# Moving the split of q and the token mixing of the feed-forward to GpSimd, and taking one key tile per visit in the attention with score bits

## The chip, the cores and the metric

One core of a Trainium2 chip runs the whole kernel. The metric is device time in microseconds (us) of one launch. The engines are TensorE (PE in the profile; PEld is its weight load), VectorE (DVE), ScalarE (ACT), GpSimd (POOL), and SyncE (SP), which here issues nearly all the DMAs.

## What is computed

The input is 8 batches of 512 tokens with 128 channels, in float32. Eight residual blocks follow one another, each on a layer-normalised input: attention with rotary embedding, feed-forward, attention with "score bits", feed-forward, plain attention, mixture of experts, ALiBi attention, mixture of experts. Every attention has 16 heads of 8 channels. Cut to what the change touches:

```python
def ffn(x, W_r, W_k, W_v, mu_r, mu_k):
    x_prev = concatenate([zeros, x[:, :-1]], axis=1)      # the token before
    xr = mu_r * x + (1 - mu_r) * x_prev                   # token mixing
    xk = mu_k * x + (1 - mu_k) * x_prev
    r = sigmoid(xr @ W_r.T)
    k = square(relu(xk @ W_k.T))
    return r * (k @ W_v.T)

def attention_with_bits(x):                               # causal
    scores = alpha * tanh(q @ k.T / beta) + hamming_and_transform_terms(x)
    return softmax(scores) @ v @ W_out.T
```

## The kernel before

**Runs, groups and ticks.** The attention of one batch in one layer is a run; there are 32 runs: rope for batches 0 to 3, bits for 0 to 3, flat for 0 to 3, the same three for batches 4 to 7, then ALiBi for all 8. A run has 4 groups of 4 heads, a group has 16 score tiles (4 key tiles of 128 by 4 heads), and each engine's program is written out tick by tick, one score tile a tick, 2048 ticks in all. Each engine executes its own list in order; semaphores alone couple them.

**One tick.** TensorE makes a tile for the row maximum of a later group (or, in bits runs, a tile of the bit terms) in one of 4 PSUM banks of `ps_max`, then a score tile in one of 3 banks of `ps_st` (L810, L807; L1245 and L1247 for the bits and the mask). VectorE reduces the maximum tiles (L1951), or in bits runs adds the bit terms to the tanh (L1974). ScalarE takes the exp out of the score bank (L1431); in bits runs it takes the tanh there and the exp in place later (L1446). Bits and ALiBi are causal, so the tiles of key tiles 0, 1, 2, 3 are 512, 384, 256 and 128 columns wide. q and k are float32 numbers split into three bfloat16 parts, so that a bfloat16 product of stacked parts keeps the precision.

**Products with V.** `times_v` (L1288) multiplies the probabilities with V in float32. It takes `PV_KT = 2` key tiles at a visit: for group G at ticks 16G + 14 (tiles 0 and 1) and 16G + 22 (tiles 2 and 3). The first visit waits until VectorE has transposed the output of the group before (`o_read`, at tick 16G + 7 of VectorE's list).

**Side work.** The layer norms, projections, feed-forwards and expert layers that feed later runs are chains of stages (`CHAINS`), spread over windows of some 62 ticks (`side_windows`, `STEPS`): a stage's generator yields the step at which its next instruction enters the engine's list. The chain with the first feed-forward and the projection for the bits attention lies in runs 1 to 4 and 13 to 16, that with the second feed-forward and the projection for the flat attention in runs 5 to 8 and 17 to 20, that for rope in runs 9 to 12, those for ALiBi in runs 21 to 28; the split of q stands about 70 to 85% into the window. Side products use the same 4 banks as the maximum tiles. The expert layers have a second list beside the first.

**The split.** `split` writes a value as three bfloat16 parts with four instructions: copy to bfloat16, subtract, copy, subtract. GpSimd splits k (`split_k`, L1493 to L1499), VectorE splits q (`split_q`, L1636 to L1645); then SyncE writes both parts to DRAM (`write_parts`, L863 and L867), and later loads the stacks of each group from there (L930, L935). VectorE also splits `hs`, the tanh of the bits, into the same buffer as the parts of q, 8 times.

**The feed-forward.** The mixing is folded into four weight matrices in setup (L374 to L379); TensorE then makes each product in two passes, of the current and of the previous token (L1106 and L1107 for k; L1113 and L1114, four pairs, for r). ScalarE takes relu and tanh, GpSimd squares (L1535), TensorE multiplies with W_v (L1120), VectorE finishes.

**Setup and start.** Setup runs on all engines with GpSimd splitting a bias row (L335 to L341); then the chain of batch 0 runs alone up to its first stacks.

## Time and profile before

| | us |
|---|---|
| median of 3 runs | 2242.65 (2241.96 to 2244.97) |
| the profiled execution | 2236.99 |
| its span, first to last instruction | 2235.2 |
| TensorE's mean granted clock over the span | 0.923 |

The profiled execution is one run of the program with the profiler on; all rows below are from it, and times count from its span's start. A clock of 1.0 is 2.4 GHz, 0.5 is 1.2 GHz. Matmuls are pipelined, so their busy times overlap; register, branch and semaphore instructions are not counted as busy. fp32 products appear as two instructions each.

### The profile page before, as it was taken

How to read it: one execution, taken by the hardware profiler on the slowest of the kernel's cores; microseconds unless marked ns; L12 is line 12 of the kernel's file. 1: busy time of each engine (PE TensorE's matmuls, PEld its weight loads, DVE VectorE, ACT ScalarE, POOL GpSimd, SP SyncE). 2: the span in 40 equal slices, each digit the busy share in tenths (PEclk: the TensorE clock that was granted, in tenths of full speed). 3: DMA queues.
4: the chain of work that ended last, by engine and by line, in shares of the span. 5: the costliest groups of instructions: out<-in, count | busy, mean ns of one | idle time of the engine just before them, and what ended most of it. 6: DMA issues, size and time to landing. Idle time of an engine off the chain costs nothing.

```text
span 2235.2 us, 44908 instructions
## 1 busy us (share of the span) xinstructions
PE 1868.8 (84%) x16093; PEld 828.4 (37%) x16093; DVE 1701.8 (76%) x4085; ACT 1272.1 (57%) x2893; POOL 409.7 (18%) x520
## 2 busy tenths in 40 slices
PE   1699898888898889888888888898889889888874
PEld 0133333344343223232333444333334445555542
DVE  6798886777788888877767778887877658787752
ACT  0255567788565555545558888565555436554440
POOL 4111112211111111121322211111111221122212
PEclk9699999899899999999999999999999889998985
DMA  1321233343112121212123332121212212322100
GB/s 54 91 70 42 58 89 102 91 109 84 41 41 62 59 69 50 69 47 54 48 74 103 101 94 75 48 59 58 62 54 80 72 45 80 91 85 61 56 23 12
DMA packets 126630, 148.81 MB, mean 67 GB/s; under 512 B 42487, under 2 KB 103074, under 8 KB 126406
## 3 DMA queue, kind: packets, MB, share of 16 engines
q1 hardware_dynamic: 123360, 142.99, 22.1%
q0 software_dynamic: 1344, 2.08, 0.5%
q8 instruction: 128, 2.10, 0.4%
q10 hardware_dynamic: 1704, 0.87, 0.2%
q14 instruction: 94, 0.77, 0.1%
HBM read 101.65 MB, written 43.71 MB: 65 GB/s over the span
## 4 chain that ended last, share of the span: by engine, by line
PE 45%; DVE 30%; issue 9%; ACT 6%; DMA 4%; POOL 3%; SPq 1%; POOLq 0%; ACTq 0%; DVEq 0%
PE n_ps_o L1288 13%; DVE n_neg_max L1951 13%; PE n_ps_st L810 5%; PE n_ps_max L810 5%; PE n_ps_max L1030 3%; PE n_ps_max L807 3%; ACT n_probs L1431 3%; DVE n_probs L1974 2%; DVE n_o_t L1986 2%; PE n_ps_max L1245 2%; DVE n_stats L1619 2%; PE n_ps_st L807 2%; ACT n_probs L1446 1%; PE n_ps_max L1020 1%; PE n_ps_max L1084 1%
## 5 line engine op out<-in xcount | busy, mean ns | idle before, releaser
L1431 ACT ACTIVATE n_probs<-n_ps_st 128x512 f32<-128x512 f32 (+3 forms) x2048 | 1009.0, 525 | 791.9 <-PE n_ps_st L810 334.0
L1951 DVE TENSOR_REDUCE n_neg_max<-n_ps_max 128x1 f32<-128x512 f32 x1376 | 887.0, 667 | 277.6 <-PE n_ps_max L810 100.4
L810 PE MATMUL n_ps_st<-w_q_ring,w_k_ring 98*128 98x512 bf16 (+7 forms) x1536 | 502.5, 337 | 17.2 <-ACT n_probs L1431 14.1
L1288 PE MATMUL n_ps_o<-n_probs,w_vx 128*9 128x512 f32 (+3 forms) x4096 | 450.4, 561 | 0.4 <-ACT n_probs L1431 0.4
L810 PE MATMUL n_ps_max<-w_k_ring,w_q_ring 96*128 96x512 bf16 (+3 forms) x1024 | 347.1, 357 | 56.1 <-DVE n_neg_max L1951 23.3
L1974 DVE SCALAR_TENSOR_TENSOR n_probs<-n_probs,w_alpha,n_ps_max 128x256 f32<-128x256 f32 (+3 forms) x512 | 263.2, 535 | 100.2 <-PE n_ps_max L1247 69.1
L1446 ACT ACTIVATE n_probs<-n_probs 128x256 f32<-128x256 f32 (+3 forms) x512 | 255.0, 502 | 1.4 <-DVE n_probs L1974 1.1
L807 PE MATMUL n_ps_max<-w_k_ring,w_q_ring 96*32 96x512 bf16 x2048 | 218.8, 403 | 25.4 <-DVE n_neg_max L1951 12.5
L807 PE MATMUL n_ps_st<-w_q_ring,w_k_ring 98*32 98x512 bf16 x2048 | 214.4, 398 | 1.1 <-ACT n_probs L1446 1.1
L810 PEld LDWEIGHTS n_ps_st<-w_q_ring,w_k_ring 98*128 98x128 bf16 (+1 forms) x1536 | 154.1, 101 | 155.8 <-ACT n_probs L1431 63.8
L810 PEld LDWEIGHTS n_ps_max<-w_k_ring,w_q_ring 96*128 96x128 bf16 x1024 | 102.2, 100 | 258.1 <-DVE n_neg_max L1951 98.3
L1245 PE MATMUL n_ps_max<-n_hq_ring,n_hk_stack 117*128 117x256 bf16 (+3 forms) x512 | 157.7, 312 | 42.2 <-DVE n_probs L1974 25.5
L1478 POOL TENSOR_TENSOR n_ve<-n_mv,w_eps 128x4 f32<-128x4 f32 x80 | 16.0, 200 | 941.4 <-DVE n_mv L1624 798.1
L1288 PEld LDWEIGHTS n_ps_o<-n_probs,w_vx 128*9 128x9 f32 x4096 | 96.0, 94 | 227.6 <-issue 182.9
L1247 PE MATMUL n_ps_max<-w_mask_kq,w_ident_bf 128*128 128x128 bf16 x512 | 114.9, 228 | 0.0
L807 PEld LDWEIGHTS n_ps_max<-w_k_ring,w_q_ring 96*32 96x32 bf16 x2048 | 61.3, 98 | 138.6 <-DVE n_neg_max L1951 60.8
L1273 PE MATMUL n_ps_st<-w_mask_kq,w_ident_bf 128*128 128x128 bf16 x512 | 111.9, 225 | 0.0
L1221 PE MATMUL n_ps_max<-w_mask_qk,w_ident_bf 128*128 128x128 bf16 x512 | 102.2, 225 | 0.0
L1245 PEld LDWEIGHTS n_ps_max<-n_hq_ring,n_hk_stack 117*128 117x128 bf16 x512 | 50.4, 98 | 131.0 <-DVE n_probs L1974 76.1
L1986 DVE STREAM_TRANSPOSE n_o_t<-n_ps_o 128x512 f32<-128x512 f32 x128 | 90.4, 706 | 8.0 <-PE n_ps_o L1288 8.0
L1493 POOL CAST n_k_parts<-n_k 128x512 bf16<-128x512 f32 (+1 forms) x40 | 24.7, 618 | 374.8 <-ACT n_k L1360 176.0
L1020 PE MATMUL n_ps_max<-w_ident,n_xn 128*128 128x128 f32 x256 | 44.6, 301 | 53.1 <-DVE n_xn L1630 48.8
(290 smaller groups left out, 2156.8 us busy)
## 6 DMA issues: line engine op xcount, KB each, us to landing
w_q_ring<-q_scratch SPq DMA_DIRECT2D x384, 96.0 KB
w_k_ring<-k_scratch SPq DMA_DIRECT2D x96, 288.0 KB
n_hq_ring<-u_scratch SPq DMA_DIRECT2D x96, 156.0 KB
k_scratch<-n_k_parts SPq DMA_DIRECT2D x32, 384.0 KB, 3.7
q_scratch<-n_q_parts SPq DMA_DIRECT2D x32, 384.0 KB, 2.6
w_k_ring<-k_scratch SPq DMA_DIRECT2D x96, 96.0 KB
u_scratch<-n_k_parts SPq DMA_DIRECT2D x8, 288.0 KB
u_scratch<-n_k_parts SPq DMA_DIRECT2D x24, 96.0 KB
```

The source lines that it names most:

```text
L807: last = nc.tensor.matmul(out[32 * u:32 * u + 32], stack[:, 4 * t + u, 32 * j:32 * j + 32], moving, start=True, stop=stop)
L810: return nc.tensor.matmul(out, stack[:, j, P * t:P * t + P], moving, start=True, stop=stop)
L1221: last = nc.tensor.matmul(out[:, keys - P:keys], w.ident_bf[:], w.mask_qk[:], start=False, stop=True)
L1245: nc.tensor.matmul(out, hk_stack[:, n % 2, q0:q0 + P], hq_ring[:, G % HQ_RING, T * j + q0:T * j + T], start=True, stop=False)
L1247: nc.tensor.matmul(out[:, 0:P], w.ident_bf[:], w.mask_kq[:], start=False, stop=True).then_inc(ring_full, 1)
L1273: last = nc.tensor.matmul(out[:, 0:P], w.ident_bf[:], w.mask_kq[:], start=False, stop=True)
L1288: last = nc.tensor.matmul(ps_o[32 * j:32 * j + HD + 1, q0:T], vx[:, r % V_RING, k, GH * g + j, :], probs[(16 * G + GH * k + j) % P_RING][: ...
L1431: return nc.scalar.activation(probs[e % P_RING][:, 0:n], ps_st[:, e % SB, 0:n], function)
L1446: nc.scalar.activation(probs[e % P_RING][:, 0:n], probs[e % P_RING][:, 0:n], ACT.Exp).then_inc(exp_done, 1)
L1951: v.tensor_reduce(neg_max[:, n % 2, qt, heads[0]:heads[-1] + 1], ps_max[:, r % RB, 0:keys * len(heads)].rearrange("p (j k) -> p j k", k=keys),
L1974: v.scalar_tensor_tensor(out=probs[e % P_RING][:, 0:n], in0=probs[e % P_RING][:, 0:n], scalar=w.alpha[:, 0:1], in1=ps_max[:, r % RB, 0:n], ...
L1986: v.transpose(o_t[:].rearrange("p b e -> p (b e)"), ps_o[:]).then_inc(o_read, 1)
```

## The change

Three things. The split of q moves from VectorE's list to GpSimd's, behind the split of k; its write on SyncE moves to later steps. The feed-forward no longer uses mixed weights: GpSimd computes x - x_prev, and mu * (x - x_prev) + x_prev for each of the two mu, in five instructions, and TensorE makes each product in one pass, the one for r first; the six instructions of setup go, and the raw weights and mu are loaded for good. In bits runs `times_v` takes one key tile at a visit, at ticks 16G + 10, 14, 18 and 22. The stages get more steps (a feed-forward 12 instead of 6), and so do the windows' paces; `hs`, which was held for the split of q, waits for its own memset instead. Not shown: some 25 readers of PSUM banks move by 0.2 of a step to the front (`yield 1` becomes `yield 0.8`), and the parts of the bits are written to DRAM at step 20.5 instead of 18.

```diff
-    for n in ("wr_cur", "wr_prev", "wk_cur", "wk_prev"):
-        w[n] = sb(n, [P, D])
+    load("w_r", [P, D], d.W_rT)
+    load("w_k", [P, D], d.W_kT)
+    load("mu_r", [P, 1], col(d.mu_r))
+    load("mu_k", [P, 1], col(d.mu_k))
...
-                v.tensor_scalar(om[:, 0:1], mu_r[:], -1.0, 1.0, ALU.mult, ALU.add)
-                link(v.tensor_scalar(om[:, 1:2], mu_k[:], -1.0, 1.0, ALU.mult, ALU.add))
-                v.tensor_scalar(w.wr_cur[:], w_r[:], mu_r[:, 0:1], None, ALU.mult)
-                v.tensor_scalar(w.wk_cur[:], w_k[:], mu_k[:, 0:1], None, ALU.mult)
-                v.tensor_scalar(w.wr_prev[:], w_r[:], om[:, 0:1], None, ALU.mult)
-                v.tensor_scalar(w.wk_prev[:], w_k[:], om[:, 1:2], None, ALU.mult)
                 v.reciprocal(w.inv_beta[:], w.beta[:])
...
-STEPS = {"load": 3, "ln": XN_AT + 4, "rope": 15, "bits": 19, "flat": 11, "alibi": 12, "post": 2, "post_flat": 8,
-         "ffn": 6, "store": 1, "moe": 14, "prep": 6, "fetch": 1, "gate": 22, "expert": 17}
+STEPS = {"load": 3, "ln": XN_AT + 4, "rope": 17, "bits": 22, "flat": 13, "alibi": 13, "post": 2, "post_flat": 8,
+         "ffn": 12, "store": 1, "moe": 14, "prep": 6, "fetch": 1, "gate": 22, "expert": 17}
-         "alibi": (0, 1.5, 3), "post": (0,), "post_flat": (2, 4), "ffn": (0, 1.5, 4), "moe": (0, 7, 9),
+         "alibi": (0, 1.5, 3), "post": (0,), "post_flat": (2, 4), "ffn": (4.4, 6.6, 10), "moe": (0, 7, 9),
...
-    pv_at = {16 * G + 4 * (kt + PV_KT - 1) + PV_LAG: (G, kt) for G in range(NG) for kt in range(0, TT, PV_KT)}
+    def visit(G):
+
+        return 1 if kind_of(G) == "bits" else PV_KT
+
+    pv_at = {16 * G + 4 * (kt + visit(G) - 1) + PV_LAG: (G, kt) for G in range(NG) for kt in range(0, TT, visit(G))}
...
-                    yield from write_parts(s, a, (11, 13))
+                    yield from write_parts(s, a, (9, 14))
-                    yield from write_parts(s, a, (8, 10) if kinds[a] == "alibi" else (8, 9))
+                    yield from write_parts(s, a, (8, 12))
...
-                    yield 17
+                    yield 20
...
                 def ffn(s, f):
                     n = no.ffn[s, f]
-                    yield 0
-                    pe.wait_ge(c.xnT, no.ln[s, 2 * f + 1] + 1)
-                    ps_c = claim(("ffn", s, f, 0), c.relu, n + 1)
-                    nc.tensor.matmul(ps_c[:], w.wk_cur[:], cur, start=True, stop=False)
-                    nc.tensor.matmul(ps_c[:], w.wk_prev[:], xnT[:, 0:T], start=False, stop=True
-                                     ).then_inc(c.ffn_ps, 1)
-                    yield 1.5
-                    ps_c = claim(("ffn", s, f, 1), c.tanh_r, n + 1)
+                    yield 4.4
+                    pe.wait_ge(c.mixed, 5 * n + 3)
+                    ps_c = claim(("ffn", s, f, 0), c.tanh_r, n + 1)
                     for t in range(TT):
-                        out = ps_c[:, P * t:P * t + P]
-                        nc.tensor.matmul(out, tok(t), w.wr_cur[:], start=True, stop=False)
-                        last = nc.tensor.matmul(out, xnT[:, P * t:P * t + P], w.wr_prev[:], start=False, stop=True)
+                        last = nc.tensor.matmul(ps_c[:, P * t:P * t + P], mid[:, P * t:P * t + P], w.w_r[:],
+                                                start=True, stop=True)
                     last.then_inc(c.ffn_ps, 1)
-                    yield 4
+                    yield 6.6
+                    pe.wait_ge(c.mixed, 5 * n + 5)
+                    ps_c = claim(("ffn", s, f, 1), c.relu, n + 1)
+                    nc.tensor.matmul(ps_c[:], w.w_k[:], act_b[:], start=True, stop=True).then_inc(c.ffn_ps, 1)
+                    yield 10
                     pe.wait_ge(c.k_act, n + 1)
...
-                    pe.wait_ge(exp_done, 16 * G + GH * (kt + PV_KT))
+                    pe.wait_ge(exp_done, 16 * G + GH * (kt + visit(G)))
...
-                    for k in range(kt, kt + PV_KT):
+                    for k in range(kt, kt + visit(G)):
...
-                    act.wait_ge(c.q_split, 3 * no.qk[s, a] + 1)
+                    act.wait_ge(c.hs_ones, n + 1)
...
 
                 def ffn(s, f):
-                    yield 1
+                    yield 5.2
                     act.wait_ge(c.ffn_ps, 3 * no.ffn[s, f] + 1)
-                    nc.scalar.activation(act_a[:], side_bank("ffn", s, f, 0), ACT.Relu).then_inc(c.relu, 1)
-                    yield 2.5
+                    nc.scalar.activation(mid[:], side_bank("ffn", s, f, 0), ACT.Tanh, scale=0.5).then_inc(c.tanh_r, 1)
+                    yield 7.4
                     act.wait_ge(c.ffn_ps, 3 * no.ffn[s, f] + 2)
-                    nc.scalar.activation(mid[:], side_bank("ffn", s, f, 1), ACT.Tanh, scale=0.5).then_inc(c.tanh_r, 1)
+                    nc.scalar.activation(act_a[:], side_bank("ffn", s, f, 1), ACT.Relu).then_inc(c.relu, 1)
...
+                def split_q(s, a, at):
+                    yield at
+                    n = no.qk[s, a]
+                    pool.wait_ge(*qk32_ready(s, a, 1))
+                    if n > 0:
+
+                        pool.wait_ge(c.q_out, 16 * n)
+                        before = sum(1 for (_, a1), m in no.qk.items() if kinds[a1] == "bits" and m < n)
+                        if before:
+                            pool.wait_ge(c.hk_out, 16 * before)
+                    split(qk32[1][:], rest[1][:], parts[1], c.q_split, 3 * n, c.q_parts)
...
                     yield from split_k(s, a, 3)
+                    yield from split_q(s, a, 7)
                     yield from split_k(s, a, 2)
+                    yield from split_q(s, a, 6)
-                    yield from split_k(s, a, 2)
-                    yield 11.5
+                    yield from plain(s, a)
+                    yield 12.5
...
                 def ffn(s, f):
-                    yield 2
+                    n, cur, prev = no.ffn[s, f], xnT[:, 1:T + 1], xnT[:, 0:T]
+                    yield 0
+                    pool.wait_ge(c.xnT, no.ln[s, 2 * f + 1] + 1)
+                    g_.tensor_tensor(act_a[:], cur, prev, ALU.subtract).then_inc(c.mixed, 1)
+                    yield 1
+                    pool.wait_ge(c.mixed, 5 * n + 1)
+                    moes = stored_before[s, f]
+                    if moes:
+                        pool.wait_ge(c.shared_stored, 16 * moes)
+                    g_.tensor_tensor(mid[:], act_a[:], w.mu_r[:, 0:1].to_broadcast([P, T]), ALU.mult).then_inc(c.mixed, 1)
+                    pool.wait_ge(c.mixed, 5 * n + 2)
+                    g_.tensor_tensor(mid[:], mid[:], prev, ALU.add).then_inc(c.mixed, 1)
+                    yield 2.8
+                    g_.tensor_tensor(act_b[:], act_a[:], w.mu_k[:, 0:1].to_broadcast([P, T]), ALU.mult).then_inc(c.mixed, 1)
+                    pool.wait_ge(c.mixed, 5 * n + 4)
+                    g_.tensor_tensor(act_b[:], act_b[:], prev, ALU.add).then_inc(c.mixed, 1)
+                    yield 8.4
                     pool.wait_ge(c.relu, no.ffn[s, f] + 1)
                     g_.tensor_tensor(act_b[:], act_a[:], act_a[:], ALU.mult).then_inc(c.k_act, 1)
...
-                def split_q(s, a, at):
...
-                    yield from split(qk32[1][:], rest[1][:], parts[1], c.q_split, 3 * n, c.q_parts, at)
...
-                    yield from split_q(s, a, 7)
...
-                        v.memset(hs, 1.0)
+                        v.memset(hs, 1.0).then_inc(c.hs_ones, 1)
-                        yield from take_v(s, a, 4)
-                    yield from split_q(s, a, {"bits": 3, "flat": 3, "alibi": 5}[kinds[a]])
+                        yield from take_v(s, a, 3.8)
...
-                    yield 12
+                    yield 15
...
-                    yield 5
+                    yield 10.8
...
```

## Rows read from the trace of the kernel before

**Rows 1.** The page, first lines: span, then busy time of each engine.
```profile
span 2235.2 us, 44908 instructions
...
PE 1868.8 (84%) x16093; PEld 828.4 (37%) x16093; DVE 1701.8 (76%) x4085; ACT 1272.1 (57%) x2893; POOL 409.7 (18%) x520
```

**Rows 2.** Busy time in a stretch: us of stretch, each engine, clock, DMA; rope, bits.
```profile
159.30:227.90 68.60, 62.61 (x343) 22.03 (x342) 56.82 (x122) 40.94 (x78) 11.57 (x16) 0.98 0.19 59
...
418.30:478.70 60.40, 52.52 (x499) 25.25 (x496) 44.37 (x108) 48.53 (x137) 9.16 (x11) 0.89 0.32 86
```

**Rows 3.** Waits of VectorE, 95.2 to 356.5 us: us in total, times, longest.
```profile
DVE n_neg_max L1951 <- PE n_ps_max L810: 34.8, 37, 3.4
```

**Rows 4.** Waits of ScalarE, 356.5 to 612.7 us.
```profile
ACT n_probs L1431 <- PE n_ps_st L810: 59.4, 52, 3.9
```

**Rows 5.** Groups of VectorE by form: count, busy us, mean ns, idle before.
```profile
L1639 DVE TENSOR_TENSOR n_q_rest<-n_q,n_q_parts 128x512 f32<-128x512 f32 x32 | 24.7, 772 | 0.2
...
L1965 DVE TENSOR_TENSOR n_max_parts<-n_neg_max,n_max_parts 128x16 bf16<-128x16 f32 x96 | 21.7, 226 | 0.0
L1645 DVE TENSOR_TENSOR n_q_parts<-n_q_rest,n_q_parts 128x512 bf16<-128x512 f32 x32 | 21.4, 669 | 0.0
...
L1636 DVE CAST n_q_parts<-n_q 128x512 bf16<-128x512 f32 x32 | 17.2, 539 | 18.3 <-ACT n_q L1358 15.3 <-ACT n_q L1360 2.7
...
L1642 DVE CAST n_q_parts<-n_q_rest 128x512 bf16<-128x512 f32 x32 | 16.4, 514 | 0.0
```

**Rows 6.** Groups of GpSimd, same columns.
```profile
L1499 POOL TENSOR_TENSOR n_k_parts<-n_k_rest,n_k_parts 128x512 bf16<-128x512 f32 (+1 forms) x40 | 49.2, 1229 | 3.2
L1495 POOL TENSOR_TENSOR n_k_rest<-n_k,n_k_parts 128x512 f32<-128x512 f32 (+1 forms) x40 | 46.9, 1172 | 3.4
L1497 POOL CAST n_k_parts<-n_k_rest 128x512 bf16<-128x512 f32 (+1 forms) x40 | 26.4, 661 | 2.6
L1493 POOL CAST n_k_parts<-n_k 128x512 bf16<-128x512 f32 (+1 forms) x40 | 24.7, 618 | 374.8 <-ACT n_k L1360 176.0 <-DVE n_k L1686 83.3 <-ACT n_k L1355 65.1
...
L1575 POOL TENSOR_TENSOR n_e_dev<-n_e_t,n_e_mean 128x512 f32<-128x512 f32 x8 | 8.3, 1041 | 62.2 <-DVE n_e_mean L1928 62.2
```

**Rows 7.** Order of time on TensorE in one feed-forward: start us, us, instruction.
```profile
504.33 1.02 PE L1107 MATMUL n_ps_max<-n_xnT,w_wk_prev 128*128 128x512 f32 x2
505.19 0.22 PE L1245 MATMUL n_ps_max<-n_hq_ring,n_hk_stack 117*128 117x128 bf16 x1
...
506.02 0.38 PE L1113 MATMUL n_ps_max<-w_wr_cur,n_xnT 128*128 128x128 f32 x2
...
507.81 0.38 PE L1245 MATMUL n_ps_max<-n_hq_ring,n_hk_stack 117*128 117x512 bf16 x1
```

**Rows 8.** As rows 2, in the 3 us from three first visits of bits runs.
```profile
366.30:369.30 3.00, 3.00 (x29) 1.20 (x29) 2.86 (x13) 1.98 (x8) 0.00 (x0) 1.00 0.28 40
...
397.30:400.30 3.00, 3.00 (x17) 0.45 (x16) 0.35 (x1) 1.07 (x3) 0.00 (x0) 0.50 0.00 0
...
1401.20:1404.20 3.00, 3.00 (x22) 0.62 (x20) 1.11 (x3) 0.58 (x2) 0.00 (x0) 0.55 0.03 5
```

**Rows 9.** Order of time at the start, 56 to 68 us.
```profile
56.14 1.21 POOL L1499 TENSOR_TENSOR n_k_parts<-n_k_rest,n_k_parts 128x512 bf16<-128x512 f32 x1
...
58.40 0.69 DVE L1645 TENSOR_TENSOR n_q_parts<-n_q_rest,n_q_parts 128x512 bf16<-128x512 f32 x1
...
67.50 1.03 PE L810 MATMUL n_ps_max<-w_k_ring,w_q_ring 96*128 96x512 bf16 x2 [12.88 <-DMA w_q_ring<-q_scratch]
```

**Rows 10.** Order of time on VectorE in setup.
```profile
17.59 2.86 DVE L378 TENSOR_SCALAR w_wr_prev<-setup_t_W_r,setup_t_om 128x128 f32<-128x128 f32 x1
```

**Rows 11.** Order of time: a subtraction alone, and one beside GpSimd.
```profile
84.18 0.17 DVE L1965 TENSOR_TENSOR n_max_parts<-n_neg_max,n_max_parts 128x16 bf16<-128x16 f32 x1
...
283.90 1.22 POOL L1499 TENSOR_TENSOR n_k_parts<-n_k_rest,n_k_parts 128x512 bf16<-128x512 f32 x1
...
284.02 1.13 DVE L1965 TENSOR_TENSOR n_max_parts<-n_neg_max,n_max_parts 128x16 bf16<-128x16 f32 x1
```

More of the change, by code:

```diff
@@ L589, in layers @@
                 number("ffn", (s, i))
+                stored_before[s, i] = count.get("moe", 0)
                 number("upd", (s, 2 * i + 1))
@@ L736, in layers @@
                      "k_split", "q_split", "k_parts", "q_parts", "k_out", "q_out", "v_ps", "v_ev", "proj_ps", "x_upd",
-                     "ffn_ps", "relu", "k_act", "tanh_r", "rv", "sw_ps", "sw_th", "sw_u", "sw_w", "z", "zT_ps", "zT",
+                     "ffn_ps", "mixed", "relu", "k_act", "tanh_r", "rv", "sw_ps", "sw_th", "sw_u", "sw_w", "z", "zT_ps", "zT",
                      "sh_ps", "sh", "x_new", "shared_stored",
-                     "hs_ps", "hs", "u_ps", "u32", "hk_split", "u_split", "hk_parts", "u_parts", "hk_out", "u_out",
+                     "hs_ps", "hs_ones", "hs", "u_ps", "u32", "hk_split", "u_split", "hk_parts", "u_parts", "hk_out", "u_out",
                      "y", "y_mv", "mean_ps", "mean", "var_in", "var_ps", "y_var", "y_eps", "y_rstd", "y_norm",
@@ L870, in rope_ @@
                 def rope_(s, a):
-                    yield from write_parts(s, a, (11, 13))
+                    yield from write_parts(s, a, (9, 14))
                 def plain(s, a):
-                    yield from write_parts(s, a, (8, 10) if kinds[a] == "alibi" else (8, 9))
+                    yield from write_parts(s, a, (8, 12))
                 def bits_(s, a):
-                    yield from write_parts(s, a, (8, 9))
+                    yield from write_parts(s, a, (8, 12))
                     n = no.bits[s]
-                    yield 17
+                    yield 20
                     sp.wait_ge(c.hk_parts, n + 1)
                     sp.dma_start(d.hk_scratch[n].rearrange("i c t -> c i t"), hk_parts).then_inc(c.hk_out, 16)
-                    yield 18
+                    yield 20.5
                     sp.wait_ge(c.u_parts, n + 1)
@@ L1317, in ln @@
                 def ln(s, n):
-                    yield XN_AT + 3
+                    yield XN_AT + 2.8
                     act.wait_ge(c.xnT_ps, no.ln[s, n] + 1)
@@ L1337, in rope_ @@
                 def rope_(s, a):
-                    yield from take_v(s, a, 7)
+                    yield from take_v(s, a, 6.8)
                 def plain(s, a):
@@ L1343, in plain @@
                     for which in range(2):
-                        yield 1.5 * which + 1
+                        yield 1.5 * which + 0.8
                         act.wait_ge(c.qk_ps, no.qk_mats[s, a] + which + 1)
@@ L1645, in split @@
                     v.tensor_tensor(out[:, 2, :], rest_, out[:, 1, :], ALU.subtract).then_inc(done, 1)
-                def split_q(s, a, at):
-                    yield at
-                    n = no.qk[s, a]
-                    dve.wait_ge(*qk32_ready(s, a, 1))
-                    if n > 0:
-                        dve.wait_ge(c.q_out, 16 * n)
-                        before = sum(1 for (_, a1), m in no.qk.items() if kinds[a1] == "bits" and m < n)
-                        if before:
-                            dve.wait_ge(c.hk_out, 16 * before)
-                    yield from split(qk32[1][:], rest[1][:], parts[1], c.q_split, 3 * n, c.q_parts, at)
                 def take_v(s, a, at):
@@ L1678, in rope_ @@
                         for i in range(2):
-                            yield 1.5 * (2 * which + i) + 1
+                            yield 1.5 * (2 * which + i) + 0.8
                             dve.wait_ge(c.qk_ps, no.qk_mats[s, a] + 2 * which + i + 1)
@@ L1691, in plain @@
                         yield 0
-                        v.memset(hs, 1.0)
+                        v.memset(hs, 1.0).then_inc(c.hs_ones, 1)
                     if kinds[a] == "alibi":
-                        yield from take_v(s, a, 4)
-                    yield from split_q(s, a, {"bits": 3, "flat": 3, "alibi": 5}[kinds[a]])
+                        yield from take_v(s, a, 3.8)
                 def bits_(s, a):
                     yield from plain(s, a)
-                    yield 12
+                    yield 15
                     n = no.bits[s]
@@ L1703, in bits_ @@
                     dve.wait_ge(c.q_out, 16 * (no.qk[s, a] + 1))
-                    yield from split(hs, hk_rest, hk_parts, c.hk_split, 3 * n, c.hk_parts, 12)
+                    yield from split(hs, hk_rest, hk_parts, c.hk_split, 3 * n, c.hk_parts, 15)
                 def post(s, a):
-                    yield 1
+                    yield 0.8
                     dve.wait_ge(c.proj_ps, no.post[s, a] + 1)
@@ L1733, in post_flat @@
                     v.bn_aggr(pmv[:], stats[:, 0, :]).then_inc(c.y_mv, 1)
-                    yield 3
+                    yield 2.8
                     dve.wait_ge(c.mean_ps, n + 1)
@@ L1754, in ffn @@
                 def ffn(s, f):
-                    yield 5
+                    yield 10.8
                     n = no.ffn[s, f]
@@ L1797, in moe @@
                     last.then_inc(c.z, 1)
-                    yield 8
+                    yield 7.8
                     dve.wait_ge(c.zT_ps, n + 1)
                     v.tensor_copy(zT[0:HID, :], side_bank("moe", s, i, 1)[0:HID, :]).then_inc(c.zT, 1)
-                    yield 10
+                    yield 9.8
                     dve.wait_ge(c.sh_ps, n + 1)
```

25 lines of the change are left out of this document (10 added, 15 removed).

## Prediction

> **What bounds it now.** Read the page first, for who is busy overall. TensorE is busy for 84% of the span, VectorE for 76%, ScalarE for 57% and GpSimd for 18% [rows 1]: no engine is full, and the one that receives work has the most room. Then read the busy time run by run, because the four kinds of attention have different limits. In a rope run, and a flat run is like it, VectorE (16 maxima a group, then layer norms, splits and updates) is busy for 83% of the time, with TensorE close by. In a bits run there are no maxima, ScalarE does a tanh and an exp for each tile, and it is the fullest engine after TensorE, at 80% against VectorE's 73% [rows 2]. TensorE's figure counts overlapping tails, so the waits say more: over the first four rope runs VectorE waits 34.8 us for a score tile of TensorE, in 37 pieces of about a microsecond [rows 3]; over four bits runs ScalarE waits 59.4 us of 256 for one, in 52 pieces [rows 4]. So it is a line of engines with short rings between them (4 and 3 banks): a burst of one starves the others, and a microsecond taken from one is worth less than a microsecond. The sum below gives each saving a credit between 0 and 1 for that.
>
> **1. The split of q leaves VectorE.** Its four instructions take 539, 772, 514 and 669 ns [rows 5], 2.49 us a batch and stage, and there are 32: 79.8 us of VectorE time go. On GpSimd the same four cost 618, 1172, 661 and 1229 ns in the split of k [rows 6], 3.68 us, 117.8 us in all. What the 79.8 us are worth lies between 0 (the time turns into waits for TensorE, as in rows 3) and all of it. One split is in the prologue (term 4). By the schedule 19 of the other 31 fall into rope or flat runs or the mixed end of the bits runs, where VectorE has 83%: credit 0.55, a little over half, since both engines are near their limit there. 12 fall into bits and late alibi runs: credit 0.3. 19 x 2.49 x 0.55 = 26 and 12 x 2.49 x 0.3 = 9: **-35 us** (0 to -77).
>
> **2. The feed-forward loses half of its first matmuls.** Before, each product is made twice (current and previous token, two weights). The second 512-column product holds TensorE from 504.33 to 505.19, 0.86 us; the eight pairs of 128 columns from 506.02 to 507.81, 1.79 us, of which half goes [rows 7]. That is 1.75 us for each of 16 layers, 28 us. Eight of them lie in bits runs, where such a burst starves ScalarE: credit 0.8, 11 us. The other eight lie in rope and flat runs: credit 0.4, 6 us. **-17 us** (0 to -28). In return GpSimd mixes the tokens with five instructions of this size. None of before is a product with a broadcast column, but L1575 is the same form with a broadcast row per head, 1041 ns [rows 6]: 5.2 us a layer, 83 us in all. GpSimd then stands at 409.7 + 118 + 83 = 611 us, 27% of the span, which is no bound by itself.
>
> **3. One key tile at a visit in bits runs.** Before, the visit for tiles 0 and 1 comes when the group's scores have shrunk to 128 columns and buy little cover. Read the stretch of 3 us from the start of each of the 32 such visits. In 15 the granted clock is 1.00 (2.4 GHz) and ScalarE gets 2.00 us of work done in the mean; in 17 it is 0.50 to 0.65 (mostly 1.2 GHz) and ScalarE gets 1.04 us [rows 8] (the first fast one, the first and the last slow one). Over a whole bits run the clock stands at 0.89 [rows 2]: the engine thins out in the small tiles, the clock falls, and the largest burst follows at half speed. The change puts the visit of tile 0 four ticks earlier, into that thin stretch, and leaves a smaller one behind it. If every slow visit became a fast one, ScalarE would gain 17 x 0.96 = 16 us; that the clock no longer falls is likely but not certain, against it stands that term 2 thins TensorE too. **-14 us** (0 to -16 by these windows; at most 0.11 x 60.4 us x 1/2 = 3.3 us a run, 27 us in eight, if the clock never fell). The earlier visit must follow the transposition of the group before, now by three ticks instead of seven; taken at nothing, since VectorE does it within about a tick of the products; were the cover gone it would be an instruction of 512 columns, some 0.7 us by [rows 5], for 32 groups, 22 us.
>
> **4. Start.** The first score waits until 67.50 for q, which VectorE finishes at 59.09 (58.40 + 0.69). On GpSimd it comes behind the split of k, which ends at 57.35 (56.14 + 1.21) [rows 9], and takes 3.7 us: 61.1, **+2 us**. In setup six VectorE instructions go. One stood for 2.86 us on a 128x128 tile [rows 10], behind a GpSimd instruction; the others gave way to the same queue, so 0 to 4 us come back: **-3 us**.
>
> **5. The shared port.** A VectorE subtraction of 16 columns takes 0.17 us alone and 1.13 us where it begins 0.12 us after a GpSimd instruction of 1.22 us [rows 11]. In the mean over 96 it is 226 ns [rows 5], so 96 x 0.056 = 5.4 us are lost to 410 us of GpSimd. Scaled by 201/410 and doubled for other forms of the kind: **+5 us**. The upper end: each of the 208 added instructions (128 + 80) strikes once, 208 x 0.96 = 200 us.
>
> The Trainium skill, "SBUF — State Buffer", section "SBUF: two separate sides", says that a GpSimd instruction and a VectorE one with two SBUF inputs, or in a two-port mode, lock each other out for the whole instruction. The trace agrees with 1.13 against 0.17 us [rows 11]; it speaks against the change, and taken at every instruction it is rival E below.
>
> **6. New waits of TensorE for GpSimd.** The first product now stands 4.4 steps into the layer, about 5.4 us in a rope run (68.6 us for 64 ticks [rows 2], 1.15 ticks a step). Subtract, multiply and add need 3.1 us after the copy of xnT, which is ready at about step 0: some 2 us of cover. The second product (6.6) has 2 us, the square (relu at 7.4, product at 10) about 1.5 us. Behind TensorE in its order stand the next score and maximum tiles, so ScalarE and VectorE would wait for any rest. I take 0.3 us a layer, **+5 us** (0 to 16 x 6.2 = 99 us, all five and the square uncovered). The split of q also comes later on SyncE (step 12 to 14 instead of 9 to 13), whose queue then holds the row maxima and the next stacks; GpSimd starts it at 7 and needs three steps of 1.23 us (1.15 x 68.6/64), so it is done by 10 or 11, and the loads of those stacks come a run or more later: nothing; a microsecond late 31 times would be 31 us. VectorE's split of `hs` waits for that write to land, since it reuses the buffer; it moves from step 12 to 15 as the write moves from 9 to 12, the same three steps: nothing, and were it late the maximum tiles behind it would wait, 8 times. The new loads of raw weights replace loads that were there: nothing. The readers' steps that move by 0.2 alter at most which of two neighbours goes first: nothing, a few microseconds either way.
>
> **Sum.** -35 - 17 - 14 + 2 - 3 + 5 + 5 = -57 us. The profiled execution took 2236.99 us around a span of 2235.2 us [rows 1], which gives 2180; it lies 5.7 us below the median of the runs, 2242.65, so on the runs' scale the forecast is **2186 us**. A change of 0.2%, 4.5 us, is about what a measurement of this kernel can tell from none.
>
> **Rivals.** A, the forecast: 2160 to 2212, chance 0.53. B: TensorE is the real limit also in rope and flat runs, term 1 is worth nothing, VectorE only waits longer: 2221. The waits of rows 3 speak for it; the 83% of VectorE against. 0.16. C, slower: GpSimd comes late in each feed-forward and TensorE stands. Terms without 6 give -62; it decides from 62/16 = 3.9 us of waiting a layer, and with all 6.2 us the time is 2242.65 - 62 + 99 = 2280. For it: one GpSimd queue now holds splits, mixing, roots and expert steps in order. Against: 2 us of cover, 27% load. 0.12. D: VectorE is the limit wherever its split stood, full credit, 45 us more: 2141. 0.11. E: the lock of the port strikes 59 of 208 times or more and eats the 57 us: 2243, no change; the 5.4 us over 410 us before speak against it. 0.08. Faster 0.53 + 0.16 + 0.11 = 0.80, same 0.08, slower 0.12. The range 2140 to 2244 leaves out C and the far half of D.
>
> **What would show it.** VectorE's busy time falls by some 75 to 80 us and GpSimd's rises to about 610. Right in term 1: rope and flat runs get 1 to 2 us shorter each; if only VectorE's waits grow there, B. Term 3: fewer of the 32 first visits at a clock under 0.65, ScalarE's waits in bits runs clearly under 59 us a four. Term 2: no pair of 512-column products in the layer, and TensorE's waits for the mixing rows near zero; some microseconds each mean C. Term 5: the mean of the 16-column subtraction stays near 0.25 us; 0.5 us means E. The forecast is wrong above all if the small waits of term 6 are not small, since everything else queues behind TensorE.

## The result and the profile after

The changed kernel takes **2159.34 us** (median of four runs, 2157.09 to 2163.98) against 2242.31 us (2230.07 to 2244.97): ratio 0.9643, 95% interval 0.9603 to 0.9682, faster by some 80 us. The forecast was 2186 us with a range of 2140 to 2244. The direction and the range held, though the time lies just below the band of 2160 to 2212 that the prediction gave its own sum. One term of the sum, the visits in the bits runs, was far too small; another, the split, came out at less than half of its size when made alone. That these two errors partly cancel is luck.

The page of the changed kernel, to be read against [rows 1]: span, and busy time of each engine.

```profile
span 2162.2 us, 44686 instructions
...
PE 1815.2 (84%) x15933; PEld 797.2 (37%) x15933; DVE 1644.1 (76%) x3951; ACT 1269.0 (59%) x2893; POOL 605.2 (28%) x728
```

The shares hardly move. GpSimd stands where the forecast had it (605 against 611 us). VectorE lost 57.7 us, not 75 to 80.

Busy time in a rope run and in a bits run of the changed kernel (columns as in [rows 2], the same two runs).

```profile
159.20:223.60 64.40, 58.24 (x326) 19.98 (x324) 53.12 (x112) 40.67 (x79) 23.49 (x27) 1.00 0.20 62
405.80:456.40 50.60, 45.20 (x489) 22.04 (x488) 43.44 (x107) 48.26 (x137) 16.09 (x19) 1.00 0.37 102
```

The rope run is 4.2 us shorter, the bits run 9.8 us, and its clock went from 0.89 to 1.00: ScalarE is now busy for 95% of it. Its waits for a score tile over the first four bits runs fell from 59.4 us [rows 4] to 28.0 us. VectorE's waits for one in the first four rope runs went only from 34.8 us [rows 3] to 31.0 us, and 9.6 us of waiting for a product with V came to them, as much as VectorE had waited there for q and its buffer before.

```profile
ACT n_probs L1425 <- PE n_ps_st L806: 28.0, 42, 3.4
```
```profile
DVE n_neg_max L1961 <- PE n_ps_max L806: 31.0, 36, 2.5
```

Where the time went is best seen by cutting each trace at the first exp of every run (and at the last exp of all) and adding up by kind, in us. The kernels below the changed one ran in sets of four, beside which the kernel before took 2238.46, 2237.65 and 2231.87 us, so go by the ratios. The columns by kind are from one profiled execution each; that of the split alone took 6 us more than its median, that of the near pairs 5.

| kernel | median | ratio to before, 95% | rope | bits | flat | alibi |
|---|---|---|---|---|---|---|
| before | 2242.31 | 1 | 553.6 | 500.8 | 551.5 | 461.2 |
| changed | 2159.34 | 0.9643 (0.9603 to 0.9682) | 551.9 | 445.6 | 536.8 | 459.6 |
| visits alone | 2200.07 | 0.9836 (0.9808 to 0.9864) | 552.5 | 458.4 | 555.2 | 464.5 |
| feed-forward alone | 2223.15 | 0.9931 (0.9907 to 0.9955) | 551.6 | 489.1 | 546.1 | 464.5 |
| split alone | 2226.00 | 0.9942 (0.9921 to 0.9962) | 548.7 | 500.9 | 546.7 | 462.6 |
| changed, two tiles a visit | 2208.18 | 0.9876 (0.9851 to 0.9901) | 552.8 | 487.9 | 539.6 | 455.6 |
| changed, split on VectorE | 2186.62 | 0.9774 (0.9740 to 0.9808) | 555.9 | 449.4 | 548.5 | 464.9 |
| changed, tiles in near pairs | 2200.25 | 0.9822 (0.9781 to 0.9862) | 556.5 | 480.5 | 539.9 | 457.2 |
| one tile a visit in all kinds | 2131.49 | 0.9518 (0.9481 to 0.9556) | 532.3 | 444.8 | 522.5 | 465.5 |

Three quarters of the gain, 55 of 73 us between the two profiled executions, lie in the eight bits runs.

The clock rows. Busy time over the four bits runs of each half (the clock is the third number from the end): before, then changed.

```profile
356.50:612.70 256.20, 222.35 (x1999) 103.80 (x2000) 195.04 (x461) 197.19 (x541) 39.56 (x48) 0.89 0.31 85
...
1184.20:1428.80 244.60, 211.08 (x1998) 100.59 (x2000) 193.54 (x460) 196.44 (x542) 40.47 (x49) 0.94 0.31 82
```
```profile
351.10:576.20 225.10, 199.00 (x1960) 92.43 (x1962) 188.09 (x447) 197.04 (x542) 74.50 (x84) 0.97 0.34 95
...
1145.50:1366.00 220.50, 193.18 (x1957) 90.72 (x1959) 187.60 (x447) 196.75 (x541) 74.51 (x84) 1.00 0.32 91
```

With two levels, 1.2 and 2.4 GHz, a stretch of t us at mean clock c holds 2(1 - c)t at the lower one. The clock records put this at 81.9 us of the bits runs before and 14.5 us after. Counted as in [rows 8], 17 of 32 first visits were slow before, and 2 of 32 visits for tile 0 are after. Three of the 32:

```profile
358.20:361.20 3.00, 2.77 (x23) 1.47 (x16) 3.00 (x9) 2.66 (x9) 0.00 (x0) 1.00 0.55 127
...
384.70:387.70 3.00, 2.18 (x18) 0.66 (x17) 3.00 (x14) 2.32 (x8) 1.29 (x3) 1.00 0.00 0
401.90:404.90 3.00, 2.98 (x32) 1.20 (x32) 1.95 (x5) 2.92 (x11) 1.82 (x3) 1.00 0.38 131
```

ScalarE gets 2.3 to 2.9 us of work done there, and 2.70 in the mean of all 32, against 1.04 in the slow windows of before and 2.00 in the fast ones. These visits come four ticks earlier, beside wider tiles, so the comparison says less than the clock does.

The added work on GpSimd, groups by form (columns as in [rows 6]), and the 16-column subtraction of [rows 5] on VectorE:

```profile
L1489 POOL TENSOR_TENSOR n_q_rest<-n_q,n_q_parts 128x512 f32<-128x512 f32 x32 | 37.2, 1162 | 2.6
...
L1493 POOL TENSOR_TENSOR n_q_parts<-n_q_rest,n_q_parts 128x512 bf16<-128x512 f32 x32 | 37.1, 1160 | 2.6
...
L1552 POOL TENSOR_TENSOR n_mid<-n_mid,n_xnT 128x512 f32<-128x512 f32 x16 | 20.4, 1275 | 1.3
...
L1550 POOL TENSOR_TENSOR n_mid<-n_act_a,w_mu_r 128x512 f32<-128x512 f32 x16 | 16.6, 1039 | 1.3
```
```profile
L1975 DVE TENSOR_TENSOR n_max_parts<-n_neg_max,n_max_parts 128x16 bf16<-128x16 f32 x96 | 26.6, 277 | 0.1
```

One feed-forward in order of time on TensorE, against [rows 7]: four 128-column products (eight instructions) in 1.16 us, one 512-column product, then the four products with W_v.

```profile
479.34 1.16 PE L1103 MATMUL n_ps_max<-w_w_r,n_mid 128*128 128x128 f32 x8
...
482.42 1.02 PE L1109 MATMUL n_ps_max<-n_act_b,w_w_k 128*128 128x512 f32 x2
...
486.31 1.16 PE L1114 MATMUL n_ps_max<-w_wv_ffn,n_act_b 128*128 128x128 f32 x8 [0.61 <-POOL n_act_b L1559]
```

The start, against [rows 9]: the end of k's split, the end of q's split, the first score.

```profile
54.55 1.15 POOL L1493 TENSOR_TENSOR n_k_parts<-n_k_rest,n_k_parts 128x512 bf16<-128x512 f32 x1
...
58.24 1.15 POOL L1493 TENSOR_TENSOR n_q_parts<-n_q_rest,n_q_parts 128x512 bf16<-128x512 f32 x1
...
67.67 2.74 PE L806 MATMUL n_ps_max<-w_k_ring,w_q_ring 96*128 96x512 bf16 x6 [14.24 <-DMA w_q_ring<-q_scratch]
```

And setup on VectorE, against [rows 10]. The removed instruction of 2.86 us is gone. The first one below took 2.86 us before as well; the second took 0.22 us before, and now stands beside a GpSimd instruction of 2.83 us.

```profile
17.77 2.86 DVE L376 TENSOR_SCALAR w_sw3g<-setup_t_sw3T,setup_t_s_g 64x128 f32<-64x128 f32 x1
...
22.46 2.45 DVE L388 TENSOR_SCALAR setup_t_twt<-setup_t_texp,setup_t_trec 16x7 f32<-16x7 f32 x1
```

### The profile page after: what moved, and what is told of

It is laid out like the page before. It is cut to its first block, busy times and chain, and to the rows that moved or that the text cites. A ratio compares the mean times of both kernels' runs of the same rounds, so it can differ in the third digit from the quotient of the medians.

```text
span 2162.2 us, 44686 instructions
## 1 busy us (share of the span) xinstructions
PE 1815.2 (84%) x15933; PEld 797.2 (37%) x15933; DVE 1644.1 (76%) x3951; ACT 1269.0 (59%) x2893; POOL 605.2 (28%) x728
## 4 chain that ended last, share of the span: by engine, by line
PE 44%; DVE 28%; issue 8%; ACT 8%; POOL 5%; DMA 3%; SPq 1%; POOLq 0%; ACTq 0%; DVEq 0%
DVE n_neg_max L1961 13%; PE n_ps_o L1282 12%; PE n_ps_st L806 5%; PE n_ps_max L806 5%; PE n_ps_max L1026 4%; ACT n_probs L1425 3%; PE n_ps_max L803 2%; DVE n_stats L1643 2%; ACT n_probs L1440 2%; PE n_ps_st L803 2%; DVE n_o_t L1996 2%; PE n_ps_max L1239 1%; PE n_ps_max L1080 1%; PE n_ps_max L1016 1%; DVE n_probs L1984 1%
## 5 line engine op out<-in xcount | busy, mean ns | idle before, releaser
L806 PE MATMUL n_ps_st<-w_q_ring,w_k_ring 98*128 98x512 bf16 (+7 forms) x1536 | 501.9, 336 | 15.4 <-ACT n_probs L1425 14.3
L1282 PE MATMUL n_ps_o<-n_probs,w_vx 128*9 128x512 f32 (+3 forms) x4096 | 441.7, 539 | 2.0 <-DVE n_o_t L1996 1.3
L806 PEld LDWEIGHTS n_ps_st<-w_q_ring,w_k_ring 98*128 98x128 bf16 (+1 forms) x1536 | 152.8, 100 | 155.4 <-ACT n_probs L1425 64.8
L1282 PEld LDWEIGHTS n_ps_o<-n_probs,w_vx 128*9 128x9 f32 x4096 | 87.6, 92 | 201.0 <-issue 152.9
```

The source lines that it names most:

```text
L806: return nc.tensor.matmul(out, stack[:, j, P * t:P * t + P], moving, start=True, stop=stop)
L1282: last = nc.tensor.matmul(ps_o[32 * j:32 * j + HD + 1, q0:T], vx[:, r % V_RING, k, GH * g + j, :], probs[(16 * G + GH * k + j) % P_RING][: ...
```

## The experiments

Each of the twelve kernels was timed in five rounds beside the kernel before.

**One part at a time.** The visits alone:

```diff
+    def visit(G):
+        return 1 if kind_of(G) == "bits" else PV_KT
-    pv_at = {16 * G + 4 * (kt + PV_KT - 1) + PV_LAG: (G, kt) ...
+    pv_at = {16 * G + 4 * (kt + visit(G) - 1) + PV_LAG: (G, kt) ...
```

> The kernel before, with part 3 alone: in bits runs the products with V take one key tile at a visit. Theory C (clock): the traces of before and after show half-clock time in the bits runs falling from 81.9 us to 14.5 us, and 55 of the 73 us that the profiled executions differ by lie in those eight runs; if the visits alone do this, the half-clock time in bits runs falls under 30 us and the gain is 30 to 45 us (2197 to 2212). Theory F (the forecast's terms): the visits are worth 14 us (2228), and the bits runs gained the rest from the two other parts.

Ratio 0.9836, -37 us, as theory C had it. Over the bits runs the clock rows are now these.

```profile
356.90:587.50 230.60, 204.95 (x1997) 96.62 (x1999) 194.84 (x462) 197.36 (x541) 39.94 (x49) 0.98 0.34 94
...
1162.60:1390.40 227.80, 202.89 (x1998) 96.73 (x1999) 193.04 (x460) 196.87 (x542) 40.05 (x49) 0.99 0.32 88
```

17.1 us at the lower clock instead of 81.9, and 42.4 us less time. Cut into groups of 16 tiles: before, in 18 of 32 groups the clock falls, and they take 16.90 us in the mean, the 14 others 14.04 us. Now it falls in 4 of 32, and the 28 others take 13.53 us.

The feed-forward alone (the token mixing and raw weights, with the diff's small shifts of step; the split stays on VectorE):

```diff
+                    g_.tensor_tensor(act_a[:], cur, prev, ALU.subtract).then_inc(c.mixed, 1)
...
-                    nc.tensor.matmul(ps_c[:], w.wk_cur[:], cur, start=True, stop=False)
-                    nc.tensor.matmul(ps_c[:], w.wk_prev[:], xnT[:, 0:T], start=False, stop=True
+                    nc.tensor.matmul(ps_c[:], w.w_k[:], act_b[:], start=True, stop=True).then_inc(c.ffn_ps, 1)
```

> The kernel before with the token mixing of the feed-forward on GpSimd and half of the matmuls there, and with the readers' small shifts of step; the split of q stays on VectorE and the visits take two key tiles. Theory F: -17 for the matmuls, -3 for setup, +5 for waits on GpSimd and some +2 for the port: -13 us (2229). Theory C: the same or less, -5 to -15 us (2227 to 2237), with half-clock time in bits runs still above 50 us.

Ratio 0.9931, -15 us, as both theories had it: bits runs -11.7, flat -5.4, rope -2.0.

The split alone (`split_q` from VectorE to GpSimd with its steps, and the small shifts):

```diff
-                    dve.wait_ge(*qk32_ready(s, a, 1))
+                    pool.wait_ge(*qk32_ready(s, a, 1))
...
-                    yield from split(qk32[1][:], rest[1][:], parts[1], c.q_split, 3 * n, c.q_parts, at)
+                    split(qk32[1][:], rest[1][:], parts[1], c.q_split, 3 * n, c.q_parts)
```

> The kernel before with the split of q on GpSimd and the readers' small shifts of step; feed-forward and visits as before. Theory F: -35 for VectorE's time, +2 at the start, +3 for the port: -30 us (2212). Theory C: the freed 80 us of VectorE turn mostly into waits for TensorE, so -5 to -15 us (2227 to 2237), and half-clock time in bits runs stays above 50 us.

Ratio 0.9942, -13 us, where the forecast's terms gave -30. VectorE's busy time did fall, by 58.7 us, but in the first four rope runs its waits for a score tile grew from 34.8 us [rows 3] to 41.2 us, and a wait of 10.3 us for a product with V came, while one of 7.0 us for q went.

```profile
span 2230.5 us, 44908 instructions
...
PE 1864.8 (84%) x16093; PEld 835.0 (37%) x16093; DVE 1643.1 (74%) x3957; ACT 1269.0 (57%) x2893; POOL 515.9 (23%) x648
```
```profile
DVE n_neg_max L1951 <- PE n_ps_max L810: 41.2, 46, 2.9
DVE n_o_t L1986 <- PE n_ps_o L1288: 10.3, 1, 10.3
```

**The visits taken back.**

```diff
-        return 1 if kind_of(G) == "bits" else PV_KT
+        return PV_KT
```

> The changed kernel with part 3 undone: two key tiles at a visit in bits runs too. Theory C: the clock falls again in bits runs (over 50 us at half) and 30 to 45 us are lost: 2189 to 2204. Theory F: the visits carry 14 us: 2173. If the first run of this set shows a small gain and this one a large loss, the visits need the two other parts for their worth.

Ratio 0.9876, some 50 us slower than the changed kernel; the bits runs are back at 78.5 us of lower clock. The product of the feed-forward's and the split's ratios is 0.9873: these two simply add up.

**What about the visits keeps the clock up.** First the size without the place: one tile at a visit, the even tile's visit one tick ahead of the odd one's.

```diff
+    def at(G, kt):
+        if visit(G) == 1:
+            return 4 * (kt - kt % 2 + 1) - (kt + 1) % 2
+        return 4 * (kt + PV_KT - 1)
...
```

> The changed kernel, still with one key tile at a visit in bits runs, but the visit of the even tile stands one tick ahead of that of the odd one instead of four: the burst is cut in two and stays where the pair stood. Theory P (place): what keeps the clock up is a visit in the stretch of small score tiles, where 16 of the 18 falls of the kernel before begin ahead of the first visit; moved back, the clock falls in bits runs again (over 45 us at half) and the time is 2190 to 2208. Theory S (size): what counts is that no burst is of two tiles; the time stays at 2159 to 2167 with under 25 us at half.

Ratio 0.9822, 2200 us, most of the loss: smaller bursts in the old place are worth 8 us of 49 by the medians, or 12 of 52 by the ratios with a margin of 11. The clock falls again (64.8 us):

```profile
357.60:601.70 244.10, 211.81 (x1954) 93.60 (x1956) 189.66 (x447) 198.12 (x541) 74.74 (x85) 0.92 0.32 87
...
1176.10:1412.50 236.40, 206.03 (x1954) 93.55 (x1956) 189.54 (x447) 197.62 (x541) 74.49 (x84) 0.95 0.31 85
```

Then the place without the size: whole pairs in bits runs, the first of a group two ticks earlier.

```diff
+        early = 2 if kind_of(G) == "bits" and kt == 0 else 0
+        return 4 * (kt + PV_KT - 1) - early
...
```

> The changed kernel with two key tiles at a visit in bits runs, as with part 3 undone, but the first visit of a group two ticks earlier. The burst is whole, only its place moves towards the stretch of small score tiles. Theory P: half or more of the 49 us comes back, 2160 to 2185, and half-clock time in bits runs falls under 45 us. Theory S: nothing, 2203 to 2212. Waits of TensorE for the exp of the second tile would show as its own waits at the first product and are the third way, 2210 or more.

Ratio 0.9885 (0.9855 to 0.9914), 2210.85 us: no time came back, and 61.4 us stand at the lower clock instead of 78.5. Theory P in its simple form, under 45 us, falls. The time by itself does not settle it, since the third way of the expectation came too: the early pairs now wait for the exp of their second tile. With two tiles in the old place there is no such wait.

```profile
354.50:599.00 244.50, 205.50 (x1958) 95.76 (x1959) 188.07 (x447) 196.08 (x542) 74.50 (x84) 0.94 0.32 87
...
1170.30:1416.40 246.10, 206.00 (x1958) 97.36 (x1959) 187.96 (x447) 195.90 (x542) 74.47 (x84) 0.94 0.30 82
```
```profile
PE n_ps_o L1286 <- ACT n_probs L1444: 15.2, 24, 0.9
```

By the reckoning of half the time at the lower clock, 17.1 us less of it are some 8.5 us, and these waits are 15.2 us. So the run shows that a place two ticks earlier leaves most of the falls, not what such a place would be worth without the waits.

What fits all of these is the spacing. Pairs stand 8 ticks apart, early pairs 6 and 10, near pairs 7 and 1, single tiles 4. Of the 18 falls before, 16 begin between two visits, 4 to 9 us after the last and 0.3 to 6.7 us ahead of the next (2 begin with a visit). Where single tiles come every four ticks, few falls are left: 2 in the changed kernel and 4 with the visits alone, against 16 with near and with early pairs. That the spacing is the cause was put together from the runs; no run tested it by a fifth spacing.

The same question outside the bits runs:

```diff
-        return 1 if kind_of(G) == "bits" else PV_KT
+        return 1
```

> The changed kernel with one key tile at a visit in all four kinds of runs. In rope and flat runs no score tile is followed by so thin a stretch, and VectorE and TensorE share the limit. Theory P: outside bits runs nothing to win by place, within 10 us of 2159, most likely 2155 to 2165. Theory S: smaller bursts help everywhere, the 142 us at half clock outside bits runs shrink, and 15 to 40 us are won: 2119 to 2144.

Ratio 0.9518, 2131.49 us, 28 us below the changed kernel: theory P was wrong about these runs. The rope runs got 19.6 us shorter and the flat runs 14.3, and the time at the lower clock there went from 114.9 to 75.1 us; the ALiBi runs got 5.9 us longer. (The 142 us of the expectation do not come out of the clock records: outside bits runs the changed kernel has those 114.9 us and 64.9 in ALiBi runs.) And with near pairs in all kinds:

> The changed kernel with one key tile at a visit in all kinds of runs, but the even tile's visit one tick ahead of the odd one's: bursts cut in two, left where the pairs stood. Theory S (outside bits runs the size of a burst counts): the 28 us that single tiles won there stay, while the bits runs fall back as they did before with this placing: 2200 - 28 = 2172, between 2165 and 2180. Theory P (the place counts there too): nothing is won outside bits runs, 2192 to 2206.

2194.31 us, ratio 0.9806 (0.9768 to 0.9845), by the interval no different from 0.9822 with near pairs in the bits runs alone: most of what single tiles win outside bits runs also goes when they are not spread out. In the profiled execution the rope and flat runs are 7.9 us shorter than in the changed kernel, where spread tiles brought 33.9, and the ALiBi runs again 5.9 us longer.

**Why the split alone was worth so little.** VectorE writes the first part of q alone; the second and third are left out (zeros or old values stand there), and GpSimd gets nothing:

```diff
-                    yield from split(qk32[1][:], rest[1][:], parts[1], c.q_split, 3 * n, c.q_parts, at)
+                    if n == 0:
+                        v.memset(parts[1][:, 1:NPART, :], 0.0)
+                    v.tensor_copy(parts[1][:, 0, :], qk32[1][:]).then_inc(c.q_parts, 1)
```

> The kernel before, where VectorE writes the first part of q alone and the second and third parts are left out (zeros or old values stand there): 62.5 us of VectorE's 79.8 us of splitting are gone, and GpSimd gets no work for them. Theory B (TensorE is the limit also in rope and flat runs): 5 to 15 us are won, as by the move to GpSimd alone, 2223 to 2233. Theory G (the freed time is worth its 0.45 on the mean, and GpSimd's handover and the port ate it in the move): 62.5 x 0.45 = 28 us, 2210.

Ratio 0.9915 (0.9886 to 0.9944), -19 us, between the two. Instructions of 62.5 us left VectorE, nothing came to GpSimd, and 19 us were won: a credit of 0.30. Scaled to 79.8 us it is 24. Alone the move gave 13; the 11 us between can be the handover, but the intervals (13 to 26 us here, 9 to 18 there) overlap.

And the same part in company, the changed kernel with q split on VectorE:

> The changed kernel with part 1 undone: q is split on VectorE, the feed-forward and the visits are as changed. Alone, the move was worth 13 us and the three parts together gave 15 us more than the sum of each alone. If the visits and the split are what reinforce each other (TensorE freed, VectorE the next limit), 20 to 30 us are lost here: 2179 to 2189. If not, 10 to 15 us: 2169 to 2174; and then the visits and the feed-forward are the pair.

Ratio 0.9774: the split is worth 0.9774 - 0.9643 = 0.0131, 29 us with a margin of 12. Alone it was 13 with a margin of 5. The difference, 16 us, is little more than its own margin of 13, so that the parts reinforce each other is likely, not shown. Visits and feed-forward together (0.9836 x 0.9931 = 0.9768 against 0.9774) simply add up, and so do feed-forward and split. That leaves visits and split as the pair, which no run had without the feed-forward.

**Runs 14 and 15.** These two rope runs, which also hold a routed expert chain, grew from 142.6 to 155.0 us. TensorE stood 4.73 us there for GpSimd, in order of time:

```profile
1023.23 0.38 PE L806 MATMUL n_ps_st<-w_q_ring,w_k_ring 98*128 98x512 bf16 x1
1028.34 1.11 PE L1190 MATMUL n_ps_max<-w_ident,n_e_sq 128*128 128x128 f32 x4 [4.73 <-POOL n_e_sq L1613]
```
```profile
1022.16 1.66 POOL L1610 TENSOR_TENSOR n_e_rs<-n_e_ve,w_neg_half 128x8 f32<-128x8 f32 x1
1023.79 1.03 POOL L1544 TENSOR_TENSOR n_act_a<-n_xnT 128x512 f32<-128x512 f32 x1
1024.90 1.04 POOL L1550 TENSOR_TENSOR n_mid<-n_act_a,w_mu_r 128x512 f32<-128x512 f32 x1
1026.02 1.26 POOL L1552 TENSOR_TENSOR n_mid<-n_mid,n_xnT 128x512 f32<-128x512 f32 x1
1027.24 1.04 POOL L1613 TENSOR_TENSOR n_e_sq<-n_e_dev,n_e_coef 128x512 f32<-128x512 f32 x1
```

Three mixing instructions, 3.4 us, stand ahead of the expert's product. The clock was down for 6.8 us from 1027.8 us on, and for 13.7 us of run 14 and as much of run 15, against 3.4 us in each before. One step mends the order:

```diff
-                    yield 11
+                    yield 9.3
                     pool.wait_ge(c.e_coef, k + 1)
```

> The changed kernel with one step of GpSimd moved: in one of the routed expert chains the last product of the expert stands ahead of the first three instructions of a feed-forward's token mixing instead of behind them; nothing else changes its order on that engine but one layer norm's root late in the kernel. In the changed kernel TensorE waited 4.73 us there, and the clock stood at half for 27 us in this run and the next, against 7 us before; they took 12.4 us longer than before. If the wait behind the mixing is the cause, 8 to 12 us come back (2147 to 2151); if it was chance or something else in these runs, nothing (2156 to 2162).

The wait became 1.6 us and run 14 took 78.4 instead of 85.9 us, its clock 0.98 instead of 0.92:

```profile
990.50:1076.40 85.90, 71.66 (x348) 24.81 (x346) 58.74 (x124) 42.09 (x81) 27.92 (x31) 0.92 0.17 47
```
```profile
990.50:1068.90 78.40, 67.16 (x348) 23.88 (x346) 57.82 (x124) 42.08 (x81) 27.32 (x30) 0.98 0.18 52
```

Run 15 kept its time (69.8 against 69.1 us, both at a clock of 0.90; 65.1 before), so the fall there has another cause, which stays open. Over the whole kernel the medians are 2157.68 and 2159.34 us, ratio 0.9635 (0.9592 to 0.9677): 7.5 us are won in that run of the profiled execution, and the total doesn't show them, since it varies by more from one execution to the next (2149 to 2164 us).

> One key tile at a visit in all kinds of runs, and the expert's last product ahead of the token mixing on GpSimd. In the kernel with single tiles everywhere TensorE waited 3.6 us at that place against 1.6 us with the order mended, and the clock held; so 2 us, 2126 to 2132, if that wait is all; as little as 2120 if the mended order also keeps the clock elsewhere.

2131.26 us, ratio 0.9513 (0.9476 to 0.9550), the same as with single tiles alone. Single tiles in all kinds beat the changed kernel by 28 us; the mended order adds nothing that can be measured.

## Why the prediction was right, and where not

**Term 3, one tile at a visit (-14, measured -37 alone and about -50 on top of the others).** The clock was the right mechanism: it falls ahead of the first visit, and with the changed visits it stays up. The prediction laid this to tile 0's earlier visit; that place alone does not do it, as the early pairs show. The cover for the transposition, taken at nothing, was nearly that: TensorE waits 1.3 us for it in all. The size failed in two places. The value was read from windows of 3 us at the visits, while the clock fell up to 6.7 us ahead of them and stayed down for 4.6 us in the mean and up to 10. And the bound, "at most 0.11 x 60.4 us x 1/2 = 3.3 us a run, 27 us in eight, if the clock never fell", halved twice: a mean of 0.89 already is the lost share, so a TensorE-bound run loses 0.11 x 60.4 = 6.6 us. By the same reckoning the 81.9 us at half speed of the clock records cost 41 us over the eight runs. Of the 42.4 us that the visits alone took off them, (81.9 - 17.1)/2 = 32 are the clock by this reckoning. What the other 10 are is not shown; smaller bursts in the old place gave the bits runs 7.4 us, of which the clock, 13.7 us less at the lower level, explains 6.9. The Trainium skill, "TensorE: Matmul & The Clock Gate", section "HAM oscillation — how this bites in real kernels", reckons the penalty in the same way, as half of the time at the lower clock. The 32 of 42.4 us here bear it out as the larger part.

**Term 1, the split (-35).** The credits of 0.55 and 0.3 failed: the whole part measured -13 alone, where -35 + 2 for the start and some 3 for the port would be -30, and freeing VectorE without giving GpSimd more work gave 0.30. The 79.8 us were too large as well, since busy time fell by only 58.7 us. TensorE is the nearer limit also in rope and flat runs, as rival B had it, though not to the point of "worth nothing". In its profiled execution rope and flat runs together got 9.7 us shorter, against 26 in the forecast, and bits and alibi runs did not at all.

**Term 2, the feed-forward (-17, with setup and waits -13 to -15).** Right in size: -15 us, split as forecast (11 in bits runs, measured 11.7; 6 in rope and flat, measured 7.4).

**Term 4, start and setup (+2 and -3).** q was ready at 59.39 us, not 61.1, against 59.09 before [rows 9], and the first score came 0.17 us later, not 1 us earlier. Setup gave k's split 1.65 us instead of 3: part of the 2.86 us passed on to the instructions behind, L388 above with 2.45 us. By single parts, the first score starts at 70.52 us with the split alone and at 66.02 us with the feed-forward alone, against 67.50: +3.0 and -1.5, where kernels that begin alike differ by up to 1.8.

**Term 5, the port (+5).** The subtraction went from 226 to 277 ns [rows 5], 96 x 0.051 = 4.9 us on this form alone, twice what the term held for it. The working, scaled by GpSimd's load, did not hold: with single tiles in all kinds GpSimd does the same work (604.5 us) and the mean is 216 ns, with the feed-forward alone (494.7 us) it is 183. So the load alone does not set it, more likely which instructions happen to meet, and the sum of 5 is luck. The rule of the Trainium skill, "SBUF — State Buffer", section "SBUF: two separate sides", bites at single places (19 of 96 over 0.4 us, 8 before), far from every instruction; rival E is out.

**Term 6, waits for GpSimd (+5).** In the feed-forward it was right: TensorE waits 1.3, 0.4 and 7.6 us for mixing and square, and 3.2 us for ScalarE, where it waited 5.9 us for ScalarE before: +6.6 us. Mixing takes 5.66 us a layer, not 5.2, as the two additions take some 1.27 us. Rival C's mechanism, one queue in which mixing stands ahead of others' work, did come, at one place that the term had not listed: the expert's product in run 14. Of the 12.4 us that runs 14 and 15 grew by, the mended order gave back 7.5 in run 14.

```profile
PE n_ps_max L1114 <- POOL n_act_b L1559: 7.6, 12, 1.2
...
PE n_ps_max L1109 <- ACT n_mid L1377: 3.2, 7, 0.5
...
PE n_ps_max L1103 <- POOL n_mid L1552: 1.3, 3, 0.5
```

So the total came out between forecast and rival D, and not by D's mechanism (full credit for VectorE): by some three times the forecast's gain in the visits, and less in the split. The three parts alone sum to -65 us of the 80; the other 15, with a margin of 13, stay unexplained.

## What to carry to other kernels

A mean clock of c over a stretch that TensorE bounds costs (1 - c) of it; read that for a whole run, not for a window around one burst. Where large products are put between small ones, try them spread evenly: here a burst cut in two but left in place brought 8 to 12 us of some 50, a whole burst two ticks earlier brought none, and single products at even distances brought all. And when work moves to an engine that is nearly idle, look down its queue for what short, urgent instruction now stands behind it.

## What had not been expected of the hardware

VectorE lost four instructions a batch that last 2.49 us, 79.8 us in all, and its busy time fell by only 58.7 us when nothing else moved. Most of it is that neighbours overlap in the records: without the records of these 128 instructions the busy time of the kernel before is 61.5 us less, not 79.8 (on GpSimd, for instance, the next one starts at 55.64, where the last ends at 54.55 + 1.15 = 55.70). So a sum of durations overstates what a removal frees.

A wait of 4.73 us on TensorE cost more than itself: the clock fell at its end, and 3.1 us less of waiting went with 7.5 us less in that run, in one profiled execution of each kernel.
